# Four-layer adaLN stack on eight cores: operand stacks of the two softmax attentions gathered by DMA through an image in device memory

## Chip, cores and metric

The kernel runs on all 8 cores of one Trainium2 chip, each core with its own sample (512 tokens of 128 channels, kept as 128 partitions x 512 columns). The metric is the device time of the slowest core in microseconds.

## What is computed

Four layers, each an attention and a feed-forward block with adaptive layer norm. The change touches the attentions of layers 2 and 3, whose references, cut to what matters, are these (layer 2: 16 heads of 8 channels, causal; layer 3: 8 heads of 16 channels, no mask, heads summed at the end):

```python
def _L2_attn_ref(x, w_qkv, b_qkv, w_out, b_out):
    ...
    attn = jnp.einsum('bhqd,bhkd->bhqk', q, k) * scale
    attn = jnp.where(causal[None, None], attn, -jnp.inf)
    attn = jax.nn.softmax(attn, axis=-1)
    out = jnp.einsum('bhqk,bhkd->bhqd', attn, v)
    return out.transpose(0, 2, 1, 3).reshape(B, T, C) @ w_out + b_out

def _L3_attn_ref(x, Wq, bq, Wk, bk, Wv, bv, gamma, beta):
    ...
    scores = jnp.einsum('bhsd,bhtd->bhst', q, k) / jnp.sqrt(jnp.asarray(dk, x.dtype))
    p = jax.nn.softmax(scores, axis=-1)
    att = jnp.einsum('bhst,bhtd->bhsd', p, v)
    return att.reshape(S, B, D, H).sum(axis=-1).reshape(B, S, D)
```

Behind layer 2's attention stands a mixture of eight low-rank experts (f2), behind layer 3's attention a block that picks 63 tokens by a router and runs a small attention and feed-forward on them (f3).

## The kernel before

Queries and keys are float32. Their products are made in bfloat16: q and k are each split into three bfloat16 parts (`a2_hi`, `a2_mid`, `a2_parts` and the same for a3, by ScalarE and VectorE), and the six products of parts that matter (`PRODUCTS`) are summed by one matmul over a stack of rows. A stack holds, for one head, the part rows in the order of the products, and two rows that carry the row maximum. Before the change TensorE builds every stack: `stack` (L1229) multiplies the three parts with tables of ones and zeros (`choose`, 3 MB, loaded into the space of the first feed-forward's weights) in three matmuls into a PSUM bank, and ScalarE or, for the first, VectorE copies the bank to the tile (`stack_out`, L1322, L1325; VectorE L1402). Eight query and eight key tiles serve each attention. A tile of the causal attention holds two heads in its halves (`width` 8, also called a2), a tile of the full one a single head (`width` 16, a3). A pair of heads takes four steps n, one for each 128 queries.

`att_pe`, `att_act`, `att_dve` and `att_pool` are software pipelines over n, written out by hand. In step n TensorE does, in this order: a stack build for a coming pair (`next_stack`, if `stack_due` names one), the transposed scores of step n - 7 (L1268), the product with the values of step n - 9 (L1287, float32), once in a pair the transposition of the row maxima (L1297), and the scores of step n for both halves (L1311). VectorE reads the scores out of two PSUM banks for their row maximum (L1420 causal, L1423 full), and splits the maxima of a pair (L1432, L1438); ScalarE and VectorE copy the transposed maxima into the query stack (L1355, L1411); ScalarE takes the exponentials (L1348); GpSimd cuts the diagonal (L1377). A score matmul waits until VectorE has read the same bank of the step before. Builds of the causal attention come at n = 0, 3, 4, 7, ..., 24, 27, those of the full one at n = 0 to 11, besides the first pair's, which stand ahead of the loop.

Everywhere in the program `warm()` (L359 to L366) stands ahead of waits of TensorE. It issues some matmuls of zeros, 128x256 in bfloat16, into a bank that is free. Their number comes from the list `WARM`, one entry for each call, in the order of the calls; inside the loops, `warm()` does nothing from n = 7 on (`place["bank"]` is None), and such a call takes no entry.

SP issues all DMAs from one queue: the loads, at the point where f0 is done the table of ones, after the causal attention's residual (`ln_x2`) the mask, at the end the output.

The layer norms (`ln_pe`, `ln_act`, `ln_dve`) work on two halves of 256 columns: mean (L386), square, variance (L390), logarithm and exponential, product and shift.

Of the kernel before, what the change touches and what calls it, by code (L numbers as in the profile page):

```python
# [6 lines left out]
BF16 = mybir.dt.bfloat16  # L7
# [19 lines left out]
D16 = 16  # L27
# [69 lines left out]
PRODUCTS = ((0, 0, 1, 1, 0, 2), (0, 1, 0, 1, 2, 0))  # L97


STACK_ROWS = {HD4: 64, D16: 128}  # L100


def row_of(width):

    c = np.arange(STACK_ROWS[width])
    if width == D16:
        return np.where(c < 96, c // D16, 6), c % D16
    return np.where(c < 32, c // HD4, np.where((c >= 34) & (c < 50), 4 + (c - 34) // HD4, 6)), np.where(c < 32, c, c - 34) % HD4
# [8 lines left out]
def stack_table():  # L117
    p = np.arange(128)[:, None]
    table = np.zeros((128, 2, 3, 2, 8, 128), dtype=np.float32)
    for w, width in enumerate((HD4, D16)):  # L120
        term, dim = row_of(width)
        for part in range(3):
            for which in range(2):
                for member in range(32 // width):
                    chosen = (p % 32 == width * member + dim[None]) & (np.array(PRODUCTS[which] + (3,))[term][None] == part)
                    for g in range(4):
                        r = slice(32 * g, 32 * g + 32)
                        if width == HD4:
                            table[r, 0, part, which, 4 * (g % 2) + member, 64 * (g // 2):64 * (g // 2) + 64] = chosen[r]
                        else:  # L130
                            table[r, 1, part, which, 2 * g + member] = chosen[r]
    return bf16_bits(table.reshape(128, -1))

# [10 lines left out]
def earlier_table():  # L144
# [24 lines left out]
SHARED = {  # L169
# [37 lines left out]
def build(nc, d, out):  # L207
    with ExitStack() as ctx:
# [49 lines left out]
        choose_bits = f12[:, 0:6144].bitcast(I32)  # L258
        choose = f12[:, 0:6144].bitcast(BF16).rearrange("p (w j k s c) -> p w j k s c", w=2, j=3, k=2, s=8)
# [887 lines left out]
        parts = ((q2_part, k2_part), (q_part, k_part))  # L1147
        q_stack = [bf_view(u[p // 2])[:, p % 2, :] for p in range(8)]
# [59 lines left out]
        def built(width, n):  # L1208

            return sum(1 for e in range(n + 1) if stack_due(width, e) is not None) + 2 * units_of(width)  # L1210
# [6 lines left out]

        def value_at(width, p, half, j):
            per = 32 // width
            return 64 * ((4 * j + p // per + 2 * half) * per + p % per)  # L1220

        def att_pe(pe, width, a, value_copy):
            causal = width == 8
            steps, sb_, pb = steps_of(width), 32 * a, 8 * a

            def stack(which, unit, bank):

                for j in range(3):
                    i = nc.tensor.matmul(ps[bank], choose[:, a, j, which, tile_of(width, unit), :], parts[a][which][j], start=(j == 0), stop=(j == 2))  # L1229
                i.then_inc(sem("att_st"), 1)  # L1230
# [10 lines left out]
            def next_stack(n, which, unit):  # L1241

                warm()
                pe.wait_ge(sem("att_stA"), 16 * a + 2 * unit + which)
                if n % 4 >= 2 and max_due(width, n - n % 4 + 1) is not None:
                    pe.wait_ge(sem("att_mrowA"), pb + max_due(width, n - n % 4 + 1) + 1)
                    pe.wait_ge(sem("att_mrowD"), pb + max_due(width, n - n % 4 + 1) + 1)
                stack(which, unit, X_BANK)

            for n in range(steps + LAG + PV_LAG + 1):  # L1250
# [40 lines left out]
                if m is not None:  # L1291
# [3 lines left out]
                    pe.wait_ge(sem("att_stA"), 16 * a + built(width, n))  # L1295
# [3 lines left out]
                if n < steps:  # L1299
# [15 lines left out]
        def att_act(act, width, a):  # L1315
            causal = width == 8
            steps, sb_, pb = steps_of(width), 32 * a, 8 * a

            def stack_out(which, unit, bank):
                act.wait_ge(sem("att_st"), 16 * a + 2 * unit + which + 1)  # L1320
# [17 lines left out]
            for n in range(steps + LAG + PV_LAG):  # L1338
# [12 lines left out]
                if m is not None:  # L1351

                    act.wait_ge(sem("att_m"), pb + m + 1)
                    row = 32 if causal else 96
# [34 lines left out]
        def att_dve(dve, width, a):  # L1389
            causal = width == 8  # L1390
            steps, sb_, pb = steps_of(width), 32 * a, 8 * a
# [8 lines left out]
            for unit in range(units_of(width)):  # L1400
                dve.wait_ge(sem("att_st"), 16 * a + 2 * unit + 2)
                nc.vector.tensor_scalar(k_stack[tile_of(width, unit)], ps[FIRST_BANKS[unit][1]], k("minus")[:, a:a + 1], None, ALU.add).then_inc(sem("att_stA"), 1)  # L1402
            for n in range(steps + LAG + PV_LAG):
# [3 lines left out]
                if m is not None:  # L1407

                    dve.wait_ge(sem("att_m"), pb + m + 1)
                    s = stack_of(width, m, 1)[0]  # L1410
# [763 lines left out]
        def _(sync):  # L2174
# [5 lines left out]
            sync.dma_start(choose_bits, d["stack_const"]).then_inc(sem("choose_in"), 16)  # L2180
            sync.wait_ge(sem("ln_x2"), at("ln_x2", 2))
            sync.dma_start(msk, d["mask"].rearrange("(t p) c -> p t c", p=128)).then_inc(sem("mask_in"), 16)
            for v in range(2):
# [48 lines left out]
def packed(a, core):  # L2232
# [36 lines left out]
    p.update({"const": constant_table()[0], "stack_const": stack_table(), "earlier": earlier_table(), "spread": spread_table()})  # L2269
# [19 lines left out]
```

## Time and profile before

| | |
|---|---|
| median of 3 runs (lowest to highest) | 366.29 us (365.35 to 371.67) |
| the profiled execution, by its own time | 368.69 us |
| its span, slowest core (core 3) | 367.0 us |
| spans of the 8 cores | 360.4 to 367.0 us |
| TensorE busy | 339.2 us (92%) |
| VectorE, ScalarE, GpSimd busy | 214.1, 150.6, 31.0 us |
| causal attention on core 3 | about 136.8 to 205.6 us |
| full attention on core 3 | about 266.3 to 318.3 us |

The span runs from the first to the last instruction of a core; the execution's own time is somewhat longer. The time line gives, for each instruction or run of equal ones, its start, its duration in us, engine, line and operation, and in brackets the idle time of the engine ahead of it with what ended it. `PEclk` is the granted clock of TensorE as a share of 2.4 GHz. A matmul's duration has its way through the array in it, so runs of them overlap by some tenths of a us.

### The profile page before, as it was taken

How to read it: one execution, taken by the hardware profiler on the slowest of the kernel's cores; microseconds unless marked ns; L12 is line 12 of the kernel's file. 1: busy time of each engine (PE TensorE's matmuls, PEld its weight loads, DVE VectorE, ACT ScalarE, POOL GpSimd, SP SyncE). 2: the span in 40 equal slices, each digit the busy share in tenths (PEclk: the TensorE clock that was granted, in tenths of full speed). 3: DMA queues.
4: the chain of work that ended last, by engine and by line, in shares of the span. 5: the costliest groups of instructions: out<-in, count | busy, mean ns of one | idle time of the engine just before them, and what ended most of it. 6: DMA issues, size and time to landing. Idle time of an engine off the chain costs nothing.

```text
span 367.0 us, 6108 instructions; the slowest of 8 cores (360.4 to 367.0 us)
## 1 busy us (share of the span) xinstructions
PE 339.2 (92%) x2474; PEld 193.5 (53%) x2474; DVE 214.1 (58%) x559; ACT 150.6 (41%) x259; POOL 31.0 (8%) x62
## 2 busy tenths in 40 slices
PE   6999979999898999999798989999999999998996
PEld 3677668558663564233223643446644222677773
DVE  5644624377565657767863367753557573237763
ACT  2223231446443443566746425222535758330132
POOL 5000000000000016122123000000030000000000
PEclk9999987899998999999989999999999999999999
DMA  7999929100000000000000210000000000000000
GB/s 146 323 300 275 288 78 294 51 2 4 4 1 0 2 0 0 2 0 3 1 0 3 65 51 1 0 0 0 2 0 2 0 0 2 0 3 1 2 0 29
DMA packets 8046, 17.72 MB, mean 48 GB/s; under 512 B 3183, under 2 KB 5713, under 8 KB 7378
## 3 DMA queue, kind: packets, MB, share of 16 engines
q1 hardware_dynamic: 8018, 17.33, 15.8%
q8 instruction: 19, 0.31, 0.4%
q14 instruction: 9, 0.07, 0.1%
HBM read 17.07 MB, written 0.26 MB: 47 GB/s over the span
## 4 chain that ended last, share of the span: by engine, by line
PE 68%; DVE 19%; ACT 6%; issue 3%; DMA 1%; SPq 0%; DVEq 0%
PE banks L1287 8%; PE banks L366 6%; PE banks L1229 6%; PE banks L1311 4%; PE banks L1268 3%; PE banks L386 3%; DVE banks L1420 3%; PE banks L390 2%; PE banks L1504 2%; PE banks L1505 2%; ACT rstd L403 2%; PE banks L562 2%; DVE sq L413 1%; DVE tiles L1411 1%; DMA X<-in_x 1%
## 5 line engine op out<-in xcount | busy, mean ns | idle before, releaser
L366 PE MATMUL banks<-zerosb_wide,zerosb 128*128 128x256 bf16 x547 | 74.1, 283 | 1.3 <-POOL zerosb_wide L2207 1.3
L366 PEld LDWEIGHTS banks<-zerosb_wide,zerosb 128*128 128x128 bf16 x547 | 54.1, 102 | 18.7 <-issue 6.6
L1348 ACT ACTIVATE wide<-banks 128x1024 f32<-128x1024 f32 (+3 forms) x48 | 38.2, 809 | 8.7 <-PE banks L1268 8.4
L1287 PE MATMUL banks<-wide 128*64 128x512 f32 (+3 forms) x192 | 41.1, 518 | 0.5 <-ACT rstd L1332 0.5
L1420 DVE CUSTOM_DVE_ANT_0 banks<-banks,const 128x128 f32<-128x128 f32 (+3 forms) x64 | 30.7, 510 | 10.8 <-PE banks L1311 10.2
L1311 PE MATMUL banks<-tiles 128*128 128x512 bf16 (+4 forms) x96 | 24.6, 336 | 3.7 <-DVE small L1420 3.0
L1229 PE MATMUL banks<-tiles,f 128*128 128x512 bf16 x96 | 25.8, 385 | 2.0 <-DVE tiles L1184 0.9
L1423 DVE TENSOR_REDUCE small<-banks 128x1 f32<-128x512 f32 x32 | 20.5, 684 | 6.4 <-PE banks L1311 6.3
L1311 PEld LDWEIGHTS banks<-tiles 64*128 64x128 bf16 (+1 forms) x96 | 7.4, 94 | 25.8 <-DVE small L1420 12.2
L1268 PE MATMUL banks<-tiles 128*128 128x512 bf16 (+4 forms) x96 | 20.1, 330 | 0.2 <-ACT tiles L1355 0.2
L400 ACT ACTIVATE sq<-banks 128x256 f32<-128x256 f32 x18 | 6.9, 384 | 32.3 <-PE banks L386 32.0
L413 DVE TENSOR_TENSOR sq<-banks,rstd 128x256 f32<-128x256 f32 x18 | 6.8, 420 | 20.2 <-ACT rstd L406 20.2
L1287 PEld LDWEIGHTS banks<-wide 128*64 128x64 f32 x192 | 10.2, 136 | 14.3 <-issue 10.3
L1325 ACT ACTIVATE tiles<-banks,const 128x512 bf16<-128x512 f32 x13 | 8.9, 687 | 20.0 <-PE banks L1229 20.0
L1377 POOL TENSOR_SCALAR_AFFINE_SELECT wide<-wide 128x256 f32<-128x256 f32 x32 | 13.0, 407 | 45.2 <-ACT wide L1348 44.9
L1322 ACT ACTIVATE tiles<-banks 128x512 bf16<-128x512 f32 x16 | 9.6, 597 | 13.0 <-PE banks L1229 13.0
L1229 PEld LDWEIGHTS banks<-tiles,f 128*128 128x128 bf16 x96 | 7.3, 98 | 13.9 <-issue 3.7
L1396 DVE COPY sq<-banks 32x512 f32<-32x512 f32 x8 | 5.5, 685 | 15.1 <-PE banks L1287 15.1
L1268 PEld LDWEIGHTS banks<-tiles 64*128 64x128 bf16 (+1 forms) x96 | 5.9, 95 | 13.7 <-issue 7.0
L1411 DVE CAST tiles<-banks 2x512 bf16<-2x512 f32 x12 | 8.4, 697 | 6.0 <-PE banks L1297 5.9
L390 PE MATMUL banks<-sq,const 128*128 128x256 f32 x36 | 11.7, 456 | 0.1
L386 PE MATMUL banks<-X,const 128*128 128x256 f32 x28 | 9.5, 472 | 2.4 <-DMA X<-in_x 2.3
(455 smaller groups left out, 553.4 us busy)
## 6 DMA issues: line engine op xcount, KB each, us to landing
f<-in_stack_const SPq DMA_DIRECT2D x1, 3072.0 KB, 14.2
f<-in_L_ffn_f SPq DMA_DIRECT2D x1, 2048.0 KB, 16.1
f<-in_f_down SPq DMA_DIRECT2D x1, 2048.0 KB, 21.4
turned<-in_f_turned SPq DMA_DIRECT2D x1, 1728.0 KB, 12.2
wide<-in_wmod SPq DMA_DIRECT2D x1, 1152.0 KB, 9.5
wide<-in_mask SPq DMA_DIRECT2D x1, 1024.0 KB, 5.4
wide<-in_L_attn_Wv SPq DMA_DIRECT2D x1, 512.0 KB
w<-in_L_ffn_w SPq DMA_DIRECT2D x2, 256.0 KB, 11.6
```

The costliest lines, as they stand in the source:

```text
L366: nc.tensor.matmul(ps[place["bank"]][:, 0:256], zerosb[:], zerosb_wide[:], start=True, stop=True)
L386: nc.tensor.matmul(b[v], k("center"), src[:, half_of(v)], start=True, stop=True).then_inc(sem(f"ln_mean{th}"), 1)
L390: nc.tensor.matmul(b[2 + v], mean_m, s[:, half_of(v)], start=True, stop=True).then_inc(sem(f"ln_var{th}"), 1)
L1229: i = nc.tensor.matmul(ps[bank], choose[:, a, j, which, tile_of(width, unit), :], parts[a][which][j], start=(j == 0), stop=(j == 2))
L1268: i = nc.tensor.matmul(banks[:, t_banks(t).start + half, o:T], k_stack[s][r, 128 * j:128 * j + 128], q_stack[s][r, o:T], start=True, stop= ...
L1287: i = nc.tensor.matmul(ps[PV_BANK][64 * half:64 * half + 64, o:T], values[:, c:c + 64], exps[:, ring(v).start + half, o:T], start=v % (ste ...
L1311: nc.tensor.matmul(ps[S_BANK[half]][:, 0:L], q_stack[s][r, 128 * i:128 * i + 128], k_stack[s][r, 0:L], start=True, stop=True, tile_positio ...
L1348: nc.scalar.activation(exps[:, ring(t), o:T], banks[:, t_banks(t), o:T], ACT.Exp).then_inc(sem("att_exp"), 1)
L1377: nc.gpsimd.affine_select(exps[:, ring(t), o:o + 128], exps[:, ring(t), o:o + 128], [[0, 2], [1, 128]], ALU.is_ge, 0.0, base=0, channel_mu ...
L1411: nc.vector.tensor_copy(q_stack[s][96:98, :], ps[X_BANK][96:98, :]).then_inc(sem("att_mrowD"), 1)
L1420: nc.vector.tensor_tensor_reduce(ps[S_BANK[half]][:, 0:L], ps[S_BANK[half]][:, 0:L], k("causal")[:, T - L:T], 1.0, -3.0e38, ALU.add, ALU.m ...
L1423: nc.vector.tensor_reduce(top, ps[S_BANK[half]], AX.X, ALU.max).then_inc(sem("att_max"), 1)
```

## The change

Only the first pairs' stacks are built by TensorE and copied as before: pairs 0 and 1 of both attentions (`BUILT`: 2 tiles of 8 with `width` 8, 4 of 8 with `width` 16). For the others the rows are sorted by DMA. An image in device memory (`image8`, `image16`, 1 MB for q and 1 MB for k) has eight slots; each slot takes the whole of one part, in the order of the products, which is changed so that a part's slots are evenly spaced (`SLOTS`). SP writes each part as soon as it is made, with a source that repeats for its slots (12 DMAs causal, 6 full), waits for all of them, and then reads tile by tile (12 DMAs causal, 8 full) with a source that picks a head's rows out of every slot. The two slots that hold no part are filled long before, from a new input. TensorE, ScalarE and VectorE wait for a pair's reads (`pairs2` to `pairs7`) where they first touch its tiles. The table of ones shrinks from 6144 to 2304 words a partition. The semaphores of a2 and a3 for q, k, v and out are merged into one.

```diff
+SLOTS = {HD4: (0, 1, 2, 3, 5, 6), D16: (2, 0, 4, 1, 5, 3)}
+MAX_SLOT = {HD4: 4, D16: 6}
+BUILT = {HD4: 2, D16: 4}
...
         def stack_due(width, n):
             unit = units_of(width) * (n // 4 + 1) + (n % 4 // 2 if width == 16 else 0)
-            if unit >= 8 or (width == 8 and n % 4 in (1, 2)):
+            if unit >= BUILT[width] or (width == 8 and n % 4 in (1, 2)):
                 return None
             return (n % 2, unit)
...
+        def pairs_loaded(engine, width, p):
+            if p >= 2:
+                engine.wait_ge(sem("pairs%d" % p), 32 if width == 8 else 32 + 64)
+
+        def pairs_sync(sync, width, a):
...
+            for which, part, made, count in order:
+                sync.wait_ge(sem(name + made), at(name + made, count))
...
+                if width == 8:
...
+                        sync.dma_start(to[half][:, slots], src[64 * half:64 * half + 64].rearrange("p (o n) -> p o n", o=1).broadcast_to([64, n, 256]))\
+                            .then_inc(sem("image"), 16)
...
+            sync.wait_ge(sem("image"), 16 * (12 if width == 8 else 12 + 6))
+            for p in range(2, 8 if width == 8 else 4):
+                for tile in ((p,) if width == 8 else (p, p + 4)):
+                    for which in range(2):
+                        from_image = image[width][which].rearrange("(s p d) n -> p s d n", s=128 // width, p=8)[tile]
+                        sync.dma_start(u[4 * which + tile // 2].bitcast(I32)[:, 256 * (tile % 2):256 * (tile % 2) + 256], from_image)\
+                            .then_inc(sem("pairs%d" % p), 16)
...
                     if i == 0:
                         warm()
-                        pe.wait_ge(sem("att_stA"), 16 * a + 2 * units_of(width) * (p + 1))
+                        if p < 2:
+                            pe.wait_ge(sem("att_stA"), st0 + 2 * units_of(width) * (p + 1))
+                        pairs_loaded(pe, width, p)
...
             sync.dma_start(choose_bits, d["stack_const"]).then_inc(sem("choose_in"), 16)
+            for which in range(2):
...
+            sync.wait_ge(sem("image_rest"), 128)
+            pairs_sync(sync, 8, 0)
             sync.wait_ge(sem("ln_x2"), at("ln_x2", 2))
             sync.dma_start(msk, d["mask"].rearrange("(t p) c -> p t c", p=128)).then_inc(sem("mask_in"), 16)
+            pairs_sync(sync, 16, 1)
```

How this moves instructions shows in the order of each engine. Line numbers after the change are higher: L382 is L366 of before, L1274 is L1229, L1310 L1268, L1329 L1287, L1356 L1311, L1499 L1452, L402 and L406 are L386 and L390.

TensorE, middle of the causal attention, before (L1229 builds a stack, L1268 makes transposed scores, L1287 the product with the values, L1311 the scores):

```order
L1311 MATMUL banks<-tiles 128x384 x2
L1229 MATMUL banks<-tiles,f 128x512 x3
L1268 MATMUL banks<-tiles 128x512 x2
L1287 MATMUL banks<-wide 64x256 x2
L1311 MATMUL banks<-tiles 128x512 x2
L1229 MATMUL banks<-tiles,f 128x512 x3
L1268 MATMUL banks<-tiles 128x384 x2
L1287 MATMUL banks<-wide 64x128 x2
L1311 MATMUL banks<-tiles 128x128 x2
```

and after:

```order
L1356 MATMUL banks<-tiles 128x384 x2
L1310 MATMUL banks<-tiles 128x512 x2
L1329 MATMUL banks<-wide 64x256 x2
L1356 MATMUL banks<-tiles 128x512 x2
L1310 MATMUL banks<-tiles 128x384 x2
L1329 MATMUL banks<-wide 64x128 x2
L1356 MATMUL banks<-tiles 128x128 x2
```

The two builds of a pair are gone; the rest stands in the same order.

TensorE at the end of the causal attention, before (L366 are the zeros, L1452 the output projection, L386 and L390 mean and variance of the norm, L1494 f2's router):

```order
L366 MATMUL banks<-zerosb_wide,zerosb 128x256 x21
L1452 MATMUL banks<-sq,wout 128x512
L366 MATMUL banks<-zerosb_wide,zerosb 128x256 x6
L386 MATMUL banks<-X,const 128x256 x2
L390 MATMUL banks<-sq,const 128x256 x2
L366 MATMUL banks<-zerosb_wide,zerosb 128x256 x19
```

and after:

```order
L382 MATMUL banks<-zerosb_wide,zerosb 128x256
L1499 MATMUL banks<-sq,wout 128x512
L382 MATMUL banks<-zerosb_wide,zerosb 128x256 x21
L402 MATMUL banks<-X,const 128x256
L382 MATMUL banks<-zerosb_wide,zerosb 128x256 x6
L402 MATMUL banks<-X,const 128x256
L406 MATMUL banks<-sq,const 128x256 x2
```

The 21 zeros have moved from ahead of the projection to behind it, the six from ahead of both halves of the mean to between them, and the 19 from here to further behind.

TensorE in f3, before (L1749 gathers columns of the mask, L1766 and L1767 turn the rotated q and k, L1771 picks rows of the mask, L1776 makes the scores), with the waits:

```order
L366 MATMUL banks<-zerosb_wide,zerosb 128x256 x10
L1766 MATMUL banks<-const,tiles 128x128 [waits f3_vector]
L1767 MATMUL banks<-const,tiles 128x128
L1771 MATMUL banks<-tiles 128x64 [waits f3_scalar]
L1771 MATMUL banks<-tiles 128x64 x3
L366 MATMUL banks<-zerosb_wide,zerosb 128x256 x3
L1776 MATMUL banks<-wide 128x512 [waits f3_vector] x2
```

and after:

```order
L1796 MATMUL banks<-tiles,wide 128x128 x4
L382 MATMUL banks<-zerosb_wide,zerosb 128x256 x19
L1813 MATMUL banks<-const,tiles 128x128 [waits f3_vector]
L1814 MATMUL banks<-const,tiles 128x128
L382 MATMUL banks<-zerosb_wide,zerosb 128x256 x55
L1818 MATMUL banks<-tiles 128x64 [waits f3_scalar]
L1818 MATMUL banks<-tiles 128x64 x3
L1823 MATMUL banks<-wide 128x512 [waits f3_vector] x2
```

The 55 zeros, which stood ahead of L1740 before, now stand between L1767 and L1771 (here L1814 and L1818), and 19 instead of 10 ahead of L1766 (L1813).

## Rows read from the trace of the kernel before

**Rows 1.** The page: span, granted clock by slice, costliest group.
```profile
span 367.0 us, 6108 instructions; the slowest of 8 cores (360.4 to 367.0 us)
...
PEclk9999987899998999999989999999999999999999
...
L366 PE MATMUL banks<-zerosb_wide,zerosb 128*128 128x256 bf16 x547 | 74.1, 283 | 1.3 <-POOL zerosb_wide L2207 1.3
```

**Rows 2.** Cores; time line (start, us, ..., idle before); window (PEclk).
```profile
core 0: 360.6 us, clock 0.995
...
core 2: 363.7 us, clock 0.977
...
core 3: 367.0 us, clock 0.977
...
182.31 0.66 PE L1311 MATMUL banks<-tiles 64*128 64x256 bf16 x2 [1.31 <-DVE small L1420]
...
182.00:186.00 4.00, 3.69 (x12) 0.90 (x13) 2.66 (x12) 1.36 (x3) 0.81 (x2) 0.57 0.00 0
```

**Rows 3.** Time line of one pair of the causal attention.
```profile
163.57 0.39 PE L1311 MATMUL banks<-tiles 64*128 64x512 bf16 x2
...
164.62 0.73 DVE L1420 CUSTOM_DVE_ANT_0 banks<-banks,const 128x512 f32<-128x512 f32 x1
...
165.47 0.33 PE L1268 MATMUL banks<-tiles 64*128 64x256 bf16 x2
...
169.17 0.82 PE L1229 MATMUL banks<-tiles,f 128*128 128x512 bf16 x3
...
170.82 0.39 PE L1311 MATMUL banks<-tiles 64*128 64x512 bf16 x2
```

**Rows 4.** Time line of the full attention.
```profile
270.55 0.59 PE L1311 MATMUL banks<-tiles 128*128 128x512 bf16 x2
...
276.91 0.19 DVE L1432 CAST max_part<-small 128x8 bf16<-128x8 f32 x1
...
277.42 1.28 DVE L1423 TENSOR_REDUCE small<-banks 128x1 f32<-128x512 f32 x2
...
279.74 0.70 DVE L1411 CAST tiles<-banks 2x512 bf16<-2x512 f32 x1 [1.04 <-PE banks L1297]
...
293.47 0.61 PE L1311 MATMUL banks<-tiles 128*128 128x512 bf16 x2
...
295.45 0.61 PE L1311 MATMUL banks<-tiles 128*128 128x512 bf16 x2
```

**Rows 5.** Time line: operands made; scores of the third pair.
```profile
136.05 0.69 DVE L1184 TENSOR_TENSOR tiles<-rstd,tiles 128x512 bf16<-128x512 f32 x1
...
150.64 0.56 PE L1311 MATMUL banks<-tiles 64*128 64x128 bf16 x2
```

**Rows 6.** The page, DMA issues: KB each, us to landing.
```profile
wide<-in_mask SPq DMA_DIRECT2D x1, 1024.0 KB, 5.4
```

**Rows 7.** Time line: TensorE from the causal to the full attention.
```profile
206.56 0.82 PE L366 MATMUL banks<-zerosb_wide,zerosb 128*128 128x256 bf16 x6
...
207.30 1.13 PE L386 MATMUL banks<-X,const 128*128 128x256 f32 x4
...
219.10 0.41 PE L1518 MATMUL banks<-identb,small 128*64 128x128 bf16 x4 [0.76 <-DVE small L1613]
...
255.94 1.13 PE L386 MATMUL banks<-h,const 128*128 128x256 f32 x4 [0.19 <-DVE h L418]
```

**Rows 8.** Time line: TensorE behind the full attention.
```profile
324.87 0.38 PE L366 MATMUL banks<-zerosb_wide,zerosb 128*128 128x256 bf16 x2
...
330.00 6.17 PE L366 MATMUL banks<-zerosb_wide,zerosb 128*128 128x256 bf16 x55
...
345.26 1.00 PE L1771 MATMUL banks<-tiles 128*128 128x64 f32 x8
...
346.48 1.98 PE L1776 MATMUL banks<-wide 128*128 128x512 f32 x4
```

More of the change, by code:

```diff
@@ L94, in constant_table, with slots_of, term_rows @@
     return np.concatenate([np.asarray(v, dtype=np.float32) for v in parts.values()], axis=1), at
[L97 to L108, printed above, removed]
+PRODUCTS = ((0, 0, 0, 1, 1, 2), (0, 1, 2, 0, 1, 0))
+SLOTS = {HD4: (0, 1, 2, 3, 5, 6), D16: (2, 0, 4, 1, 5, 3)}
+MAX_SLOT = {HD4: 4, D16: 6}
+BUILT = {HD4: 2, D16: 4}
+def slots_of(width, which, part):
+    at = sorted(s for s, q in zip(SLOTS[width], PRODUCTS[which]) if q == part)
+    return slice(at[0], at[-1] + 1, at[1] - at[0] if len(at) > 1 else 1)
+def term_rows(width):
+    c = np.arange(8 * width)
+    term = np.full(8, 6)
+    for n, s in enumerate(SLOTS[width]):
+        term[s] = n
+    return term[c // width], c % width
 def bf16_bits(values):
@@ L118, in stack_table, with fill_rows @@
     p = np.arange(128)[:, None]
[L119 to L131, printed above, removed]
-    return bf16_bits(table.reshape(128, -1))
+    table = np.zeros((128, 3, 2, 6, 128), dtype=np.float32)
+    for part in range(3):
+        for which in range(2):
+            term, dim = term_rows(HD4)
+            for pair in range(BUILT[HD4]):
+                for half in range(2):
+                    table[:, part, which, pair, 64 * half:64 * half + 64] = \
+                        (p == 64 * half + HD4 * pair + dim[None]) & (np.array(PRODUCTS[which] + (3,))[term][None] == part)
+            term, dim = term_rows(D16)
+            for unit in range(BUILT[D16]):
+                table[:, part, which, 2 + unit] = (p == D16 * (4 * (unit % 2) + unit // 2) + dim[None]) & (np.array(PRODUCTS[which] + (3,))[term][None] == part)
+    return bf16_bits(table.reshape(128, -1))
+def fill_rows():
+    rows = np.zeros((2, 2, 128, T), dtype=np.float32)
+    for which, width in enumerate((HD4, D16)):
+        rows[which, 1, np.arange(128) % width < 2] = -1.0
+    return bf16_bits(rows)
 def spread_table():
@@ L256, in build @@
         f2 = f12[:, NES * EW:].rearrange("p (q c) -> p q c", c=128)
-        choose_bits = f12[:, 0:6144].bitcast(I32)
-        choose = f12[:, 0:6144].bitcast(BF16).rearrange("p (w j k s c) -> p w j k s c", w=2, j=3, k=2, s=8)
+        choose_bits = f12[:, 0:2304].bitcast(I32)
+        choose = f12[:, 0:2304].bitcast(BF16).rearrange("p (j k s c) -> p j k s c", j=3, k=2, s=6)
+        image = {width: nc.dram_tensor("image%d" % width, (2, 1024, T // 2), I32, kind="Internal").ap() for width in (HD4, D16)}
         mods = sb("mods", [128, 24])
@@ L1223, in att_pe @@
             causal = width == 8
-            steps, sb_, pb = steps_of(width), 32 * a, 8 * a
+            steps, sb_, pb, st0 = steps_of(width), 32 * a, 8 * a, 4 * a
             def stack(which, unit, bank):
                 for j in range(3):
-                    i = nc.tensor.matmul(ps[bank], choose[:, a, j, which, tile_of(width, unit), :], parts[a][which][j], start=(j == 0), stop=(j == 2))
+                    i = nc.tensor.matmul(ps[bank], choose[:, j, which, 2 * a + unit, :], parts[a][which][j], start=(j == 0), stop=(j == 2))
                 i.then_inc(sem("att_st"), 1)
@@ L1243, in next_stack @@
                 warm()
[L1244 to L1247, printed above, removed]
+                pe.wait_ge(sem("att_stA"), st0 + 2 * unit + which)
                 stack(which, unit, X_BANK)
```

37 lines of the change are left out of this document (29 added, 8 removed), and 1 row of the table SHARED.

## The prediction

> **What bounds the kernel now.** The page comes first: TensorE (PE) is busy nearly all of 367.0 us, but its costliest group is L366, matmuls of zeros that `warm()` issues ahead of a wait [rows 1]. So PE's busy share says little, and each stage has to be read for what ends last. Then the cores: the slower ones show a lower mean clock [rows 2]. Then the time lines of the two attentions and of what follows them.
>
> Loop of the causal attention [rows 3]. One pair takes 170.82 - 163.57 = 7.25 us and holds two stack builds (L1229; 0.82 us by the row, 0.75 from its start to the next instruction's). VectorE reads the two 128x512 score blocks till 164.62 + 0.73 = 165.35. The next scores need its banks, and PE goes on with L1268 at 165.47, right behind them. So the build ahead of those scores fills a hole: without it PE would wait for VectorE. The other build (169.17) stands where VectorE waits for PE, for L1311 of 170.82. One build in two is on the path.
>
> Loop of the full attention [rows 4]. Without builds VectorE bounds its start (two reductions, 1.29 us, a step, and a copy of 0.70 us a pair); once all three kinds of matmul run, PE does, at 295.45 - 293.47 = 1.98 us a step.
>
> **What the change does, step by step.** The sum is made against the profiled execution, 368.69 us with a span of 367.0. It lies 2.40 us above the median of the runs, 366.29, which I take off at the end.
>
> 1. Causal attention: 12 builds go (36 matmuls, 12 ScalarE copies). Six are of the kind on the path. Five give 0.75 us each; the first (n = 7) about 0.3, as seven zero matmuls now stand between the two score halves of n = 6. ScalarE only loses work. Gain 4.0.
>
> 2. Full attention: 8 builds go. VectorE's chain starts with casts at 276.91 and reductions at 277.42, 0.51 us later; the four steps 4 to 7 (5.2 us) and the copy (0.70) end at 283.3. Behind it come the scores of step 8 and one round of 1.98, so step 9 stands near 285.3 and step 12 at 285.3 + 3 x 1.98 = 291.2. It was 295.45 [rows 4]. Gain 4.3.
>
> 3. The transfers. In the causal attention the last third of the operands starts to be made at 136.05 [rows 5]. 1.5 MB go out and come back 128 KB at a time. The mask, 1 MB, lands in 5.4 us [rows 6], so 1.5 MB ask some 8: from 134 to 142, then pair 2 comes back near 146. Its scores start at 150.64 [rows 5]. SP has nothing else to issue then; the mask stands behind these transfers and behind the end of the attention, as before. In the full attention there are over 10 us of slack. The smaller table and the filling rows move before 100 us. Cost 0, hidden by pairs 0 and 1; what it is without that cover is rival B.
>
> 4. The table WARM is not in the diff, but `warm()` takes its counts one by one, and `next_stack` calls `warm()`. One call goes in the causal attention (n = 4) and three in the full one (n = 4, 5, 6). So each count after that stands one place too early, and four places after the second attention, as the order of instructions shows. A zero matmul costs 6.17 / 55 = 0.11 us [rows 8]. A count fitted to a wait cost nothing; in a new place it delays what is behind, and the old wait is bare.
> - Norm after the causal attention: 21 zeros stand behind L1452 where 6 stood (206.56), so L386 starts at 208.85 and not 207.30, and six more stand before its second half [rows 7]. Cost 2.2.
> - f2: 19 zeros (2.1 us) ahead of L1518, where PE had 0.76 us to wait; with the logits' start it nets 1.2 [rows 7]. Cost 1.2.
> - Norms before the full attention: 17 zeros leave the front of L386 (255.94) [rows 7] and stand between its halves. Cost 1.85.
> - Start of the full attention: 21 zeros for 7 ahead of a build, and 7 ahead of the first scores (270.55) [rows 4]: 21 x 0.11 less 0.2 of wait. Cost 2.1.
> - Norm after it: 21 zeros where 2 stood (324.87) and 7 before the second half [rows 8]: 26 x 0.11 less 0.2. Cost 2.6.
> - f3: the 55 leave a real wait at 330.00 and stand ahead of L1771 (345.26), whose row has no idle time before it; 19 stand ahead of L1766 where 10 stood. L1771 itself asks some 0.85. L1776 then starts at 345.26 + 0.7 + 6.0 + 0.85 = 352.8 and not 346.48 [rows 8]. Cost 6.35. Behind it 10 for 5, 11 for 4 and 3 for 0, 15 x 0.11, nearly all bare. Cost 1.5.
> Sum 17.8.
>
> 5. The clock. PE idles 1.31 us ahead of 182.31, and the window 182 to 186 has a granted clock of 0.57: about 3.4 of its 4 us at 1.2 and not 2.4 GHz [rows 2]. After the change six waits lose their zeros, those of 21, 19, 17, 18, 21 and 55: 1.9 to 2.3 us of idle time each, and over 6 us for the last. Each is longer than that one. The price of one half-speed stretch, from two sides: cores 2 and 3 have a mean clock 0.018 below core 0's and take 3.1 and 6.4 us longer [rows 2]; a stretch of 3.4 us lowers the mean by 1.7 / 367 = 0.0047, so it costs 0.8 to 1.7 us. Six cost 4.8 to 10. I take 7, the middle. No cost at all, or 13 if some stretches are double, are the ends for the range.
>
> The Trainium skill, "TensorE: Matmul & The Clock Gate", part 1 on the clock gate, says that the throttled clock is what an idle engine falls back to, after sustained idleness. Read strictly, only the hole of over 6 us would count. The drop behind 1.31 us [rows 2] speaks for the shorter ones too.
>
> Sum: 368.69 - 2.40 - 4.0 - 4.3 + 17.8 + 7 = 382.8; I say 382.5.
>
> **Rivals.**
> - A, the clock holds in the five shorter holes. For: the slices behind that drop are all at full clock [rows 1], so nothing there shows that zeros are needed. Against: the row of 182.31. Only the long hole costs, 1.2: 366.29 + 9.5 + 1.2 = 377. The skill's strict reading gives the same.
> - B, the image is late. A chain of write, wait and read by eight cores at once, which no row shows; all writes must have landed before the first read. It decides from the moment when pair 2 is back later than 150.64; from there each us is a us lost, as the engines have no other pair. Some 8 us over both attentions: 390. Against: 4 us of margin by the mask's row. The Trainium skill, "DMA: Bandwidth & Descriptors", anatomy of one DMA, puts a DMA's fixed cost at about 2 us, most of it the receipt of the write, heaviest for device memory. Twice that still fits the margin.
> - C, the builds stood beside waits, and the change does not give what it is made of: 382.5 + 8.3 = 391. For: half of the causal ones do. Against: VectorE waits for the matmul of 170.82.
> - D, faster: the moved zeros hide in waits wherever they land, and the 8.3 us stay: 366.29 - 8.3 = 358. For: so do nearly all of L366 up to 206. It decides if L1771 has a wait of 6 us ahead of it. Against: it has none.
>
> **How the numbers follow.** Forecast, with its clock term between 4 and 13: 0.60. A: 0.20. B: 0.09. C: 0.06. D: 0.02. Something near no change: 0.03. A measurement of this kernel tells some 2% (7.3 us) from no change, so the bounds are 359.0 and 373.6. The forecast lies above 373.6 as good as whole; of A a fifth may fall below, if the gains are 3 us more. So slower 0.91, same 0.07, faster 0.02. The range goes from 371.5 (A with larger gains) to 392 (B, C or the doubled clock).
>
> **What would show it.** Right: the causal pair at 6.5 us and not 7.25; L1776's counterpart over 6 us behind L1767's; 21 zeros ahead of the first norm; a clock of 7 or 8 tenths in slices after 206. Step 1 is wrong if the period stays at 7.25; step 2 if step 12 stands not some 18 to 19 us behind the first scores; step 3 if PE waits for DMA at the scores of pair 2; step 4 if L1776 follows L1767 as closely as before; step 5 if the clock is full after 206. A time under 372 would mean that step 4 is worth half of what I say.

## Result and the profile after

| | before | after |
|---|---|---|
| median beside each other (4 runs each) | 366.17 us | 388.99 us (387.21 to 392.66) |
| ratio | | 1.0629, 95% interval 1.0532 to 1.0727 |
| the profiled execution | 368.69 us | 387.21 us |
| its span (core 3) | 367.0 us | 385.2 us |

The changed kernel is slower by 22.8 us. The forecast was 382.5, in a range from 371.5 to 392. Some executions of the runs below, most of them in the last four, were disturbed by a slower state of the chip, and the times and ratios given here leave them out.

The page of the changed kernel, with the clock by slices and the group of the zeros, which answer to [rows 1]:

```profile
span 385.2 us, 5952 instructions; the slowest of 8 cores (379.7 to 385.2 us)
...
PEclk9999999999999986996988799999999999968997
...
L382 PE MATMUL banks<-zerosb_wide,zerosb 128*128 128x256 bf16 x518 | 71.4, 286 | 1.3 <-POOL zerosb_wide L2264 1.3
```

There are 29 fewer zeros than before: four calls are gone, so the last four entries of the list, 14, 5, 5 and 5, are no longer reached. The mean duration of one is 286 ns and was 283, though some of them run at half clock now.

Core 3 in three stretches: from the first stack build of the causal attention to the end of its products with the values, from there to the first build of the full attention, and from there to the end. The columns are the stretch, its length, PE's busy time with its instructions, the granted clock, the share of DMA and GB/s. Before:

```profile
136.80:202.84 66.04, 60.67 (x367) 0.97 0.00 1
202.84:266.29 63.45, 61.01 (x256) 1.00 0.05 17
266.29:367.00 100.71, 93.02 (x563) 1.00 0.01 3
```

and after:

```profile
131.30:196.58 65.28, 56.30 (x330) 0.87 0.18 44
196.58:270.92 74.34, 63.56 (x233) 0.93 0.07 24
270.92:385.20 114.28, 91.98 (x531) 0.92 0.06 20
```

The causal attention has 37 matmul records fewer and is only 0.8 us shorter. The middle is 10.9 us longer and the last part 13.6, both with fewer instructions than before and with a granted clock below 1.00. The first 131 us are 5.5 us shorter in this execution. They lie ahead of the change, and such differences come without it: the kernel before with only its zeros shifted (below) took 133.14 us to this point, at the same granted clock of 0.95 as the 136.80 us here. It is no gain.

The time line of PE in the causal attention (start, duration, engine, line, operation, in brackets the idle time ahead of it):

```profile
138.87 0.21 PE L1356 MATMUL banks<-tiles 64*128 64x128 bf16 x1 [0.44 <-DVE small L1467]
139.43 0.23 PE L1356 MATMUL banks<-tiles 64*128 64x128 bf16 x1 [0.35 <-DVE small L1467]
140.08 0.40 PE L1340 MATMUL banks<-identb,max_part 128*128 128x128 bf16 x4 [0.42 <-DVE max_part L1479]
...
141.87 0.50 PE L1356 MATMUL banks<-tiles 64*128 64x384 bf16 x1 [0.74 <-DVE small L1467]
142.30 1.68 PE L382 MATMUL banks<-zerosb_wide,zerosb 128*128 128x256 bf16 x7
...
159.02 0.49 PE L1356 MATMUL banks<-tiles 64*128 64x512 bf16 x2
...
165.41 0.49 PE L1356 MATMUL banks<-tiles 64*128 64x512 bf16 x2
```

A pair now takes 165.41 - 159.02 = 6.39 us, against 7.25 in [rows 3]. But ahead of that the clock has fallen: seven zeros take 1.68 us, where they take 0.94 at full clock. It stays down until about 152. It fell behind short waits: the build of step 4 is gone, and the zeros that stood ahead of the transposition of step 5 and of the scores of step 6 come one call later. This core is the worst of the eight here, with 17 us at half clock in the causal attention; the others have 3.4 to 10.

PE behind the causal attention, the place of [rows 7]:

```profile
199.32 1.85 PE L1499 MATMUL banks<-sq,wout 128*128 128x512 f32 x2 [2.53 <-DVE sq L1491]
200.96 3.46 PE L382 MATMUL banks<-zerosb_wide,zerosb 128*128 128x256 bf16 x21
...
209.58 1.62 PE L1541 MATMUL banks<-columns,h 128*128 128x8 f32 x8 [2.46 <-DVE h L434]
211.06 2.05 PE L1543 MATMUL banks<-h,turned 128*128 128x512 f32 x2
```

The wait of 2.53 us has lost its zeros. Behind it the projection takes 1.85 us and not 1.13, and the 21 zeros, one call too late, take 3.46 us ahead of the norm. After the next bare wait of 2.46 us the router's matmuls run at 2.05 us a pair instead of about 1.0. The two bare waits after that, where 17 and 18 zeros stood, left the clock up on this core (the matmuls behind them take 0.70 and 1.10 us, as at full clock):

```profile
258.72 0.70 PE L402 MATMUL banks<-h,const 128*128 128x256 f32 x2 [2.05 <-DVE h L434]
265.35 1.10 PE L1703 MATMUL banks<-h,wqk 128*128 128x512 f32 x2 [2.25 <-DVE h L434]
```

And f3, the place of [rows 8]:

```profile
344.37 1.12 PE L1787 MATMUL banks<-const,tiles 128*128 128x128 f32 x4 [7.40 <-DVE tiles L1928]
345.27 2.04 PE L1790 MATMUL banks<-wide,tiles 128*128 128x137 f32 x8
...
355.11 0.27 PE L1814 MATMUL banks<-const,tiles 128*128 128x128 f32 x1
355.22 6.17 PE L382 MATMUL banks<-zerosb_wide,zerosb 128*128 128x256 bf16 x55
361.22 1.00 PE L1818 MATMUL banks<-tiles 128*128 128x64 f32 x8
```

The 55 zeros have left the wait that they covered, which is now 7.40 us of idle time, and stand bare ahead of L1818. Of the 10.2 us at half clock that this wait brought (339.5 to 349.8), 4.9 lay within the wait itself, where TensorE had nothing to do.

SP's queue, the transfers of the causal image:

```profile
128.44 8.09 SPq L1250 DMA_DIRECT2D image<-tiles  x12
138.02 7.47 SPq L1260 DMA_DIRECT2D tiles<-image  x12
```

The reads start 6.7 us behind the first build (131.30); pair 2's scores stand at 145.89, and no instruction of PE waits for a DMA there.

### The profile page after: what moved, and what is told of

Its sections match the earlier page's. It is cut to its first block, busy times and chain, and to the rows that moved or that the text cites. A ratio compares the mean times of both kernels' runs of the same rounds, so it can differ in the third digit from the quotient of the medians.

```text
span 385.2 us, 5952 instructions; the slowest of 8 cores (379.7 to 385.2 us)
## 1 busy us (share of the span) xinstructions
PE 330.9 (86%) x2385; PEld 189.7 (49%) x2385; DVE 214.8 (56%) x559; ACT 140.1 (36%) x239; POOL 31.0 (8%) x62
## 4 chain that ended last, share of the span: by engine, by line
PE 69%; DVE 19%; ACT 6%; issue 4%; DMA 1%; SPq 0%; DVEq 0%
PE banks L382 11%; PE banks L1329 8%; PE banks L1356 4%; DVE banks L1467 3%; PE banks L402 3%; PE banks L1310 3%; PE banks L1274 2%; PE banks L406 2%; PE banks L1551 2%; PE banks L1552 2%; DVE small L1470 2%; DVE sq L429 2%; ACT rstd L419 1%; PE banks L1796 1%; DMA X<-in_x 1%
## 5 line engine op out<-in xcount | busy, mean ns | idle before, releaser
L382 PE MATMUL banks<-zerosb_wide,zerosb 128*128 128x256 bf16 x518 | 71.4, 286 | 1.3 <-POOL zerosb_wide L2264 1.3
L382 PEld LDWEIGHTS banks<-zerosb_wide,zerosb 128*128 128x128 bf16 x518 | 52.2, 104 | 19.2 <-issue 7.1
L1329 PE MATMUL banks<-wide 128*64 128x512 f32 (+3 forms) x192 | 43.7, 546 | 0.5 <-ACT rstd L1377 0.5
L1356 PE MATMUL banks<-tiles 128*128 128x512 bf16 (+4 forms) x96 | 27.6, 357 | 8.6 <-DVE small L1467 6.6
L1356 PEld LDWEIGHTS banks<-tiles 64*128 64x128 bf16 (+1 forms) x96 | 7.8, 95 | 34.7 <-DVE small L1467 17.9
L1310 PE MATMUL banks<-tiles 128*128 128x512 bf16 (+4 forms) x96 | 22.6, 353 | 0.2 <-ACT tiles L1401 0.2
L1329 PEld LDWEIGHTS banks<-wide 128*64 128x64 f32 x192 | 10.5, 142 | 16.8 <-issue 12.3
L402 PE MATMUL banks<-X,const 128*128 128x256 f32 x28 | 10.1, 475 | 3.0 <-DMA X<-in_x 2.2
L406 PE MATMUL banks<-sq,const 128*128 128x256 f32 x36 | 11.5, 428 | 0.1
L1401 ACT ACTIVATE tiles<-banks 2x512 bf16<-2x512 f32 x12 | 7.1, 588 | 10.5 <-PE banks L1340 10.3
L419 ACT ACTIVATE rstd<-banks,const 128x256 f32<-128x256 f32 x18 | 8.4, 474 | 6.7 <-PE banks L406 6.5
L1412 POOL TENSOR_TENSOR wide<-state,const 128x1024 f32<-128x1024 f32 x2 | 4.7, 2358 | 75.0 <-ACT state L1152 75.0
L1310 PEld LDWEIGHTS banks<-tiles 64*128 64x128 bf16 (+1 forms) x96 | 6.1, 97 | 8.4 <-issue 4.0
L1274 PE MATMUL banks<-tiles,f 128*128 128x512 bf16 x36 | 9.1, 381 | 1.3 <-DVE tiles L1202 1.2
```

Of the source, the lines that this page charges most:

```text
L382: nc.tensor.matmul(ps[place["bank"]][:, 0:256], zerosb[:], zerosb_wide[:], start=True, stop=True)
L402: nc.tensor.matmul(b[v], k("center"), src[:, half_of(v)], start=True, stop=True).then_inc(sem(f"ln_mean{th}"), 1)
L406: nc.tensor.matmul(b[2 + v], mean_m, s[:, half_of(v)], start=True, stop=True).then_inc(sem(f"ln_var{th}"), 1)
L1274: i = nc.tensor.matmul(ps[bank], choose[:, j, which, 2 * a + unit, :], parts[a][which][j], start=(j == 0), stop=(j == 2))
L1310: i = nc.tensor.matmul(banks[:, t_banks(t).start + half, o:T], k_stack[s][r, 128 * j:128 * j + 128], q_stack[s][r, o:T], start=True, stop= ...
L1329: i = nc.tensor.matmul(ps[PV_BANK][64 * half:64 * half + 64, o:T], values[:, c:c + 64], exps[:, ring(v).start + half, o:T], start=v % (ste ...
```

## Experiments

### The change with its zeros in place

```diff
                 if due is not None:
                     next_stack(n, *due)
+                elif n in ((4,) if causal else (4, 5, 6)):
+                    place["warm"] += 1
```

Four steps pass over the entry of the list that their build used to take.

> The change as it is, but every count of zeros back at the wait it stood at before (four calls step over an entry of the list). Theory S, the displaced zeros are the whole loss: the attentions keep what they gained in the changed kernel (0.8 us net in the causal one, 4.3 gross in the full one), so 366.2 - 5.1 = 361; 358 if the half-clock stretch of the changed kernel at 142 to 152 us goes too. Rival T, the DMA traffic of the image slows the stages behind it, or the missing builds let the clock fall in several places: 366 or more. Full clock after 206 us by S, slices at 7 or 8 tenths by T.

Measured: 359.27 us beside 366.96, ratio 0.9791 (0.9742 to 0.9841). With more rounds:

> The aligned kernel once more beside the other three, with more rounds: 359.3 us, ratio 0.979 with an interval below 1. It fixes the distance to the two kernels with fills.

Ratio 0.9799 (0.9734 to 0.9865). So what the change is made of is faster by some 2%: both intervals lie below 1, from 1.3% to 2.7% under it. The displaced zeros cost 389.0 - 359.3 = 29.7 us. Core 3 in the same three stretches:

```profile
133.08:196.43 63.35, 54.58 (x328) 0.92 0.18 45
196.43:259.88 63.45, 61.00 (x254) 1.00 0.08 26
259.88:356.40 96.52, 87.34 (x532) 1.00 0.09 25
```

The middle is as long as before, to the hundredth, at full clock with the image's traffic present. The last part is 4.19 us shorter than before, the causal attention 2.69. Rival T is out as the cause of the loss, and so is traffic that slows later stages. Its second half holds inside the causal attention: without the builds the clock falls there more often (0.92 here, 0.97 before).

### The shift alone

The kernel before, all 26 builds of its loops kept:

```diff
             def next_stack(n, which, unit):
-                warm()
+                if n not in ((4,) if causal else (4, 5, 6)):
+                    warm()
```

> The kernel before with its 24 loop builds and no image, but the same four calls of warm() skipped, so each count stands where it stands in the changed kernel. Theory S: 366.2 + 17.8 of delay + a clock price of 7 to 13 = 391 to 397, above the changed kernel by the 5 us that the attentions gained. Rival T (image or missing builds make the loss): at most 376, since the shift alone would be worth only its part.

Measured: 397.61 us, ratio 1.0813 (1.0736 to 1.0891): the shift costs 30.6 us without any of the rest, and the time lies just above the 391 to 397 expected. Its slowest core:

```profile
133.14:198.77 65.63, 58.88 (x366) 1.00 0.00 1
198.77:274.70 75.93, 65.16 (x234) 0.91 0.04 14
274.70:394.90 120.20, 97.92 (x555) 0.91 0.01 3
```

With the builds the causal attention kept a full clock on this core and on five more, though its zeros were shifted as in the changed kernel, where no core kept it throughout. The two stretches behind it lose about what they lost in the changed kernel.

### Delay and clock taken apart

At each call the larger of two counts, the one that the change puts there and the one that stood at that wait before. A part of the list, from place 62 on, where the first line is the changed kernel's:

```diff
-3, 0, 0, 0, 4, 0, 0, 7, 1, 21, 6, 0, 0, 0, 19, 0, 6, 6, ...
+3, 0, 0, 4, 4, 0, 7, 7, 21, 21, 6, 0, 0, 19, 19, 6, 6, 6, ...
```

> The changed kernel with, at each call, the larger of the count that the change puts there and the count that stood at that wait before: all the delays stay, but no wait is bare. If delay is 17.8 as I summed and the rest is clock: e1 + 17.8 = 379, with full clock after 206 us. If the clock were nearly nothing (rival A): the same time as the changed kernel, 387 to 389. If delays are small and the clock nearly all: 365 to 370.

Measured: 377.44 us, ratio 1.0288 (1.0224 to 1.0351). The slowest core:

```profile
134.62:196.35 61.73, 52.52 (x341) 0.97 0.18 46
196.35:265.92 69.57, 67.88 (x320) 1.00 0.08 25
265.92:375.70 109.78, 102.13 (x681) 1.00 0.06 21
```

All delays with a full clock behind the causal attention: 377.44 - 359.27 = 18.2 us of delay, and 388.99 - 377.44 = 11.6 us for the clock. The half clock that goes with it: the profiled core of the changed kernel has 42 us more of it behind the first build than this one has (granted clock in windows of 1 us, summed). 11.6 / 42 = 0.28 us lost for each us at half clock, or 0.94 for a stretch of 3.4 us. That compares one core with one core. The means over the eight cores of each profiled execution, in us:

| | first build to output projection | from there to the full attention's first build | the rest | of all, at half clock |
|---|---|---|---|---|
| before | 68.5 | 60.8 | 100.7 | 3.0 |
| shift alone | 68.8 | 72.1 | 119.4 | 32.9 |
| zeros in place | 66.2 | 61.0 | 96.4 | 12.5 |
| both counts | 65.0 | 67.3 | 109.8 | 7.2 |
| changed | 65.5 | 71.0 | 115.2 | 36.6 |

So on the mean core the delays cost 242.15 - 223.57 = 18.6 us and the clock 251.61 - 242.15 = 9.5 (sums of a row before rounding), for 29.4 us more at half clock: 0.32 each. The slowest core, which the metric takes, pays more than the mean one.

The opposite, all entries from place 66 on at zero:

```diff
-4, 0, 0, 7, 1, 21, 6, 0, 0, 0, 19, ...
+0, 0, 0, 0, 0, 0, 0, 0, 0, 0, 0, ...
```

> The changed kernel with all entries of the list from place 66 on at 0: no delay is left, every wait from the causal attention on is bare. The clock's price alone: e1 plus the price. By my forecast (seven or so stretches at 0.8 to 1.7 us, and as many more small ones) 361 + 10 = 371. Rival A, the clock holds over waits of 2 us: 362 to 364. If half the loss was clock (11 us or more): 373 to 380.

Measured: 378.65 us, ratio 1.0299 (1.0243 to 1.0356). That misses the forecast of 371 and lies in the band named for a clock that makes half of the loss. From step 5 of the causal attention on, no zeros at all cost 378.65 - 359.27 = 19.4 us, and the same zeros one to four calls too late cost 29.7. The clock of this kernel by slices:

```profile
PEclk9999989999999996997896899987887998567955
```

### One count, and the two halves of the list

```diff
-19, 55, 0, 0, 10
+19, 0, 0, 0, 10
```

> The changed kernel with the single entry 55 of the list at 0. By step 4 the 55 zeros stand bare ahead of f3's scores: 389.0 - 6.0 = 383. If they keep the clock up for what follows, a half-clock stretch comes back behind them: 384 to 385. If the tail is bound by another engine than TensorE: 388 to 389.

Measured: 385.38 us, ratio 1.0527 (1.0489 to 1.0564), 3.6 us less than the changed kernel. In its trace, slowest core:

```profile
357.76 1.00 PE L1818 MATMUL banks<-tiles 128*128 128x64 f32 x8
358.97 1.98 PE L1823 MATMUL banks<-wide 128*128 128x512 f32 x4 [0.21 <-DVE wide L1971]
...
373.09 1.97 PE L1857 MATMUL banks<-tiles,w 128*128 128x64 f32 x8 [0.52 <-DVE tiles L2011]
```

From L1814 to L1823 it takes 358.97 - 357.65 = 1.32 us, against 362.06 - 355.11 = 6.95 in the changed kernel: 5.6 us are gained there, near the forecast of 6.0. L1857 then takes 1.97 us where it took 1.12. The gain of 3.6 us between the medians is not clear of noise, as the intervals of the two ratios overlap. In the profiled executions the part from the full attention's first build on is 115.2 - 110.4 = 4.8 us shorter on the mean of eight cores. The rest of the 5.6 fits the clock that fell again behind; that is argued.

The counts of the changed kernel up to the end of the full attention's loop, and behind it those that fit:

> The changed kernel with the counts behind the full attention's loop back at their waits; those from the causal attention to the full one stay one place (in the full attention up to four places) early. By step 4 delays of 2.2 + 1.2 + 1.85 + 2.1 = 7.35 us; the changed kernel's trace has 10.2 + 3.4 us of half clock there that the aligned one lacks, at 0.28 us each (11.6 us of time for 42 us of half clock between the changed kernel and the one with both counts), and 3.4 + 3.4 in the causal attention: 5 to 6. So 359.3 + 7.35 + 5.5 = 372. If the two halves don't add (a delay early is cover for later): 365 to 368.

Measured: ratio 1.0120 (1.0038 to 1.0202), or 370.4 of 366 us, where 372 was expected. And the mirror image:

> The mirror image: counts aligned up to the end of the full attention's loop, shifted by four places behind it. By step 4 delays of 2.6 + 6.35 + 1.5 = 10.45 us; half clock 18.1 us there at 0.28: 5. So 359.3 + 10.45 + 5.1 = 375. Together with the early half: 12.9 + 15.6 = 28.5 against the 29.7 us between the aligned and the changed kernel. If f3's part is smaller than I summed, as the run without the 55 says (3.6 and not 6.0 gained), the 55 zeros also hold the clock up: then still 375, but 372 without them.

Measured: ratio 1.0225 (1.0154 to 1.0295), or 374.2 us, where 375 was expected. Against 0.9799 for the aligned kernel on the same chip, the first half costs 0.0321 x 366 = 11.7 us and the second 0.0426 x 366 = 15.6. The sum, 27.3, is as near to 29.7 as these intervals, some 3 us to either side, tell. As far as that the two halves add. Their middle stretches, first half shifted, then second half shifted:

```profile
197.36:271.70 74.34, 63.56 (x233) 0.93 0.08 22
```

```profile
199.18:262.65 63.47, 61.01 (x255) 1.00 0.08 28
```

The first is the changed kernel's 74.34 us, the second that of before: in these traces the stretch follows its own counts, whatever the other half's are.

### The builds given back

The aligned kernel, and TensorE issues the 20 builds of the loops again. Their result goes to the free bank and is not used; ScalarE's copies stay away.

```diff
+                elif units_of(width) * (n // 4 + 1) + (0 if causal else n % 4 // 2) < 8 and not (causal and n % 4 in (1, 2)):
+                    warm()
...
+                    for j in range(3):
+                        nc.tensor.matmul(ps[X_BANK], choose[:, j, n % 2, 2 * a, :], parts[a][n % 2][j], start=(j == 0), stop=(j == 2))
```

> The aligned kernel (359.3 us) with the 20 builds of the loops issued again by TensorE alone, at their old places and with their old zeros and waits for the bank, into the free bank; nobody copies or reads them, and the operands still come by DMA. Theory S, the 7.7 us gained are TensorE's time for the builds: 366 to 367 again, a causal pair at 7.25 us. Rival U, the gain comes from the 20 copies that ScalarE lost: 359 to 361, since those stay away. Half and half: 363.

Measured: 366.45 us, ratio 1.0017 (0.9994 to 1.0039). Its pair:

```profile
159.81 0.39 PE L1364 MATMUL banks<-tiles 64*128 64x512 bf16 x2
160.14 0.82 PE L1305 MATMUL banks<-tiles,f 128*128 128x512 bf16 x3
...
167.06 0.39 PE L1364 MATMUL banks<-tiles 64*128 64x512 bf16 x2
```

167.06 - 159.81 = 7.25 us, as before the change. The gain is in the main TensorE's time. A small part stays without the copies: from the full attention's first build to the end the eight cores take 99.6 to 99.9 us, against 100.5 to 100.8 before and 96.3 to 96.5 with the zeros in place. So 0.8 of the 4.2 us there belong to the copies that ScalarE lost or to TensorE's waits for them, and 3.4 to the builds.

### The image made late

```diff
             sync.wait_ge(sem("image"), 16 * (12 if width == 8 else 12 + 6))
+            if width == 8:
+                sync.wait_ge(sem("att_s"), 16)
```

> The aligned kernel with SP waiting ahead of the causal reads until the scores of step 7 are made (count 16 of att_s). In the aligned run the reads were issued at 142.8 us, pair 2 was needed at 150.1 and the scores of step 7 ended at 149.7; a read of 128 KB lands 2.6 us after its issue. Theory S, the transfer has some 3.6 us of slack, and beyond that each us is a us lost: pair 2 is back at about 153.5, so 3.4 us lost and a half-clock stretch of 1 to 2 behind that bare wait, 363 to 365. If the transfer is not on any path: 359. If it already delayed later pairs: more than 7 us lost.

Measured: 363.68 us, ratio 0.9931 (0.9899 to 0.9962), 4.4 us over the aligned kernel. PE at pair 2's first scores:

```profile
151.79 0.29 PE L1360 MATMUL banks<-tiles 64*128 64x128 bf16 x2 [3.33 <-DMA tiles<-image]
```

Counted from the first scores, SP issues the reads after 148.37 - 137.84 = 10.5 us here and after 142.77 - 139.24 = 3.5 us in the aligned run, so 7.0 later, and PE waits 3.33 us. So the transfer had 3.7 us of slack. Of the 4.4 us 3.3 are that wait. The remaining 1.1 fits the clock that fell behind it (the profiled core is at half clock for 6.8 us from 149 on, where the aligned kernel's has 3.4 us), but that is argued: the aligned kernel's time comes from another chip.

### Zeros where the clock fell

The aligned kernel with seven zeros ahead of step 4's scores (place 63 of the list), and:

```diff
                 if m is not None:
+                    if causal and n == 25:
+                        fill(X_BANK, 11)
                     warm()
```

The bank is free at that point, since the loop has no builds there any more.

> The aligned kernel with 7 zeros ahead of the scores of step 4, where the build's three went with the build and TensorE now waits 0.88 + 0.35 us, and 11 zeros in the stack bank ahead of the transposed maxima of step 25, where it waits 1.31 us a little later. Both half-clock stretches of the causal attention (146 to 153 and 179 to 184 in the aligned run) should go. Theory, missing cover makes the clock fall in waits of about 1.3 us: 359.3 - 1.2 to 1.7 for each = 356 to 357. Rival, the fall has another cause: 359 or, for the added zeros, 360.

Measured: 356.52 us, ratio 0.9755 (0.9728 to 0.9782). At the second place:

```profile
173.51 1.38 PE L386 MATMUL banks<-zerosb_wide,zerosb 128*128 128x256 bf16 x11
174.72 0.39 PE L1344 MATMUL banks<-identb,max_part 128*128 128x128 bf16 x4
175.59 0.55 PE L1360 MATMUL banks<-tiles 64*128 64x256 bf16 x2 [0.48 <-DVE small L1471]
```

The wait of 1.31 us has become 0.48, and the second product behind it takes 0.87 us, where it took 1.55 in the aligned kernel: the clock holds. The first place was cured on six of the eight cores; on this one the clock still fell from 146 to 150. The second fill alone:

> The aligned kernel with only the 11 zeros at step 25 of the causal attention. The run with both fills gained about 1.4 to 2.1 us over the aligned one. If each fill takes away one half-clock stretch of 3.4 to 6.8 us, this one alone is worth 1.0: 358.3, ratio 0.977. If the fall at step 4 was all: 359.3.

Ratio 0.9757 (0.9679 to 0.9836), beside 0.9799 for the aligned kernel. The intervals overlap, so the ratios settle neither the share of each fill nor the distance to the aligned kernel (0.9755 against 0.9791). The traces tell more: at step 25 the clock falls on all eight cores in both profiled executions of the aligned kernel, and on none in those with the fill. From the first build to the end the mean core takes 223.6 and 223.0 us in the aligned kernel, 221.5 with the second fill and 220.2 with both. The version with both is 2.4% under the kernel before, with an interval from 2.2% to 2.7%.

## Why the prediction was right, and where it was off

1. **Causal attention, gain 4.0: right in mechanism and size, but a new loss beside it.** The pair went from 7.25 to 6.39 us, forecast 6.5. The run without the 55 is the changed kernel up to there. Its slowest core had a clock of 0.97 in this attention, as before, and shows what the change is worth then:

```profile
136.17:197.86 61.69, 51.32 (x330) 0.97 0.18 46
```

That is 66.04 - 61.69 = 4.35 us gained. In the changed kernel's own profile 65.28 - 61.69 = 3.6 of them are lost again on core 3, at a clock of 0.87. The mean of its eight cores keeps 68.5 - 65.5 = 3.0.
2. **Full attention, gain 4.3: right.** The last part of the aligned kernel is 4.19 us shorter. With the builds given back the 7.7 us are gone. The sign that the prediction gave for this step was miscalculated: it asks for step 12 some 18 to 19 us behind the first scores, but its own sum gives 291.2 - 270.55 = 20.65, and the changed kernel's trace has 297.81 - 277.23 = 20.58.
3. **Transfers, cost 0: right.** I forecast some 4.6 us of margin for pair 2; in the aligned kernel it was 3.7. The 2 us of fixed cost that the prediction took from the Trainium skill, "DMA: Bandwidth & Descriptors", anatomy of one DMA, are stated there for DMAs that GpSimd issues. SP's agree with it: writes of 64 KB landed 2.1 us after their issue, and reads of 128 KB after 2.6 us (aligned) and 4.0 (changed).
4. **Shifted counts, cost 17.8: right.** Both counts together measured 18.2. By stretch, from the aligned kernel to the one with both: middle 6.1 (forecast 2.2 + 1.2 + 1.85 = 5.25), start of the full attention 2.0 (2.1), all behind it 11.2 (10.45). That is 19.3, somewhat more than forecast; 1.6 come off in the causal attention, whose clock was up. The prediction says that a count stands a place "too early". In the program it comes a call too late, and the sums use it so.
5. **The clock, cost 7: undersized; it measured 11.6.** This is 4.6 of the 6.5 us by which the time lies above the forecast. Of the rest 1.4 is the gain, 8.3 by the forecast and 366.2 - 359.3 = 6.9 between the medians, with the new fall of the clock in it, and 0.4 the delays. These medians come from two sessions. By the ratios, each against the kernel before beside it, the gain is 7.7, the delay 18.2 and the clock 12.5. The size of one stretch was near: 0.94, where I had 0.8 to 1.7 and took 7 / 6 = 1.17; where TensorE is busy it is 1.2 to 1.3, as the last section shows.

What was wrong is the count: one stretch for each of six bare waits, because each is longer than the 1.31 us of [rows 2]. The eight cores of the changed kernel's profile show which bare waits had the clock fall in or close behind them:

| bare wait, us | ahead of | zeros gone | cores on which the clock fell |
|---|---|---|---|
| 2.53 | L1499, output projection | 21 | 4 of 8 |
| 2.46 | L1541, router of f2 | 19 | 8 of 8 |
| 2.05 | L402, second norm | 17 | 1 of 8 |
| 2.25 | L1703, q and k | 18 | 1 of 8 |
| 2.74 | L1714, behind the full attention | 21 | 3 of 8 |
| 1.81 | L1779, router of f3 | 19, with 6 in their place | 0 of 8 |
| 7.40 | L1787, f3 | 55 | 8 of 8 |

The wait ahead of the full attention's first build, which lost 21 zeros too, was not bare: the 18 stand there now, and 0.77 us are left. So the same wait, to the hundredth, lets the clock fall on one core and not on the next. The kernel before shows it as well: of its eight cores five fell behind the 1.31 us of [rows 2] and three did not. The stretches came in other places and sizes than forecast: on core 3 3.4 us behind the first wait, 6.8 behind the second, 10.2 behind the longest, none behind the next two, and 3.4 near 326 and near 378, some 28 us behind the causal attention. Inside it step 5 counted nothing; core 3 has 13.6 us more there than the slowest core with both counts, but by the means it is 7.3 against 6.0. That 7 came within 5 us of the measured price is in part luck, as too few stretches in some places stood against too many in others.

The rivals: A (the clock holds in the five shorter waits, 377) is refuted as a whole: the kernel with both counts, where it does hold, takes 377.4, and the changed one 389.0. For the waits of 2.05 and 2.25 us A was right on seven of eight cores. The Trainium skill, "TensorE: Matmul & The Clock Gate", part 1 on the clock gate, ties the throttled clock to sustained idleness; read strictly that would have left only the wait of 7.40 us, and the rows decide against this reading: the clock fell behind 2.46 us on all eight cores. B is out by the slack that the late image measured, and TensorE nowhere waits for a DMA in the causal attention. C is out, since giving the builds back takes nearly the whole gain away. D is out: the zeros did not hide, 55 of them cost 5.6 us at one place.

## What to carry to other kernels

A list of filler counts that is consumed call by call is tied to the order of calls. An edit that drops a call elsewhere moves all later counts, and here that turned a gain of 2% into a loss of 6%. Compare the order of instructions first, then give each dropped call its entry back, and only then judge the edit. Work that is taken from a busy engine can be what held its clock: look for waits that lose their cover, also inside the loop. Whether the clock falls in such a wait differs from core to core, so one core's trace doesn't tell whether a wait needs cover: read all eight, as the slowest sets the time.

## What was not expected of the hardware

- Misplaced zeros cost more than none: 29.7 us against 19.4, both from the causal attention on. In a wrong place they delay, and the wait they left is as bare as without them.
- The clock fell behind waits of only 0.35 to 0.74 us between short matmuls (138.87 to 141.87 in the changed kernel), not only behind 1.31 us or more. It doesn't always: three of the eight cores kept their clock there, and so did the profiled core of the run without the 55. Nor does a longer wait always bring a fall (2.05 and 2.25 us above).
- One us at half clock cost 0.28 to 0.32 us of time over the whole kernel. Within one stretch the cores of a single execution can be compared. In the kernel before, from the first build to the output projection, three cores without a fall take 67.5 to 67.7 us, four with 3.4 us at half clock 68.8, and one with 6.8 us 70.1. That is 1.2 to 1.3 us for a stretch of 3.4, or 0.37 for one us, where it would be 0.5 if TensorE's work, which takes about twice as long then (seven zeros 1.68 us for 0.94), filled the stretch. Over the whole kernel it is less, as some of the half clock lies inside waits: 4.9 us of it in the wait of 7.40.
